# Feed-forward weights split once and kept, expert weights split once into memory, and an expert turn with gate/up ahead of down

**Trace summary.** One profiled execution on the slowest core, in us unless ns is written; L12 is line 12 of the kernel. 1 busy time (PEld: TensorE's weight loads), 2 busy tenths in 40 slices (PEclk: granted clock), 3 DMA queues, 4 the chain that ended last, 5 costly groups with the idle time before them and its releaser, 6 DMA issues. The chain is left out here.

```text
span 3279.3 us, 51583 instructions
## 1 busy us (share of the span) xinstructions
PE 2751.8 (84%) x13056; PEld 2165.7 (66%) x13056; DVE 2139.0 (65%) x2937; ACT 2008.4 (61%) x3911; POOL 1164.8 (36%) x977
## 2 busy tenths in 40 slices
PE   0599979889887999488888879989899894888887
PEld 0477757777775777266666657768687672666665
DVE  9433358678673333588888747657475665888887
ACT  2366647667674665277777556666666552777775
POOL 5344412222233444155555331211313111555554
PEclk9899989999998999699999989999999996999999
DMA  5133211011011332144433220111112000434333
GB/s 161 56 92 92 86 34 37 27 32 34 26 35 56 91 91 69 30 120 123 123 119 121 74 69 26 52 38 35 54 32 63 27 22 27 123 119 122 121 122 113
DMA packets 177671, 237.40 MB, mean 72 GB/s; under 512 B 21405, under 2 KB 111645, under 8 KB 177181
## 3 DMA queue, kind: packets, MB, share of 16 engines
q1 hardware_dynamic: 175456, 230.64, 23.6%
q10 hardware_dynamic: 2176, 6.29, 0.5%
HBM read 227.91 MB, written 8.95 MB: 72 GB/s over the span
## 5 line engine op out<-in xcount | busy, mean ns | idle before, releaser
L615 POOL TENSOR_TENSOR acted_f<-acted_f,w_all_f 128x512 f32<-128x512 f32 x254 | 329.1, 1295 | 527.6 <-ACT acted_f L698 303.8
L735 DVE TENSOR_TENSOR gu_low_f<-gu_raw_f,gu_high_f 128x256 fp32r<-128x256 f32 x381 | 384.6, 1034 | 160.4 <-ACT gu_high_f L689 158.7
L1152 POOL TENSOR_TENSOR wi_low_a<-w_in_a,wi_high_a 128x256 fp32r<-128x256 f32 (+1 forms) x98 | 101.7, 1038 | 525.3 <-ACT wi_high_a L1391 525.3
L1422 ACT ACTIVATE probs_a<-probs_a,minus_peak_a 128x256 f32<-128x256 f32 (+1 forms) x512 | 239.2, 470 | 26.7 <-DVE minus_peak_a L1568 26.7
L1152 POOL TENSOR_TENSOR wo_low_a<-w_out_a,wo_high_a 128x256 fp32r<-128x256 f32 x128 | 120.7, 943 | 352.8 <-ACT wo_high_a L1396 352.8
L512 DVE TENSOR_TENSOR prod_f<-acted_f,banks 128x512 f32<-128x512 f32 x128 | 88.0, 688 | 227.7 <-ACT acted_f L491 227.7
L649 PE MATMUL bank<-h_high_f,dn_high_f 128*128 128x512 f32 x254 | 110.4, 435 | 119.4 <-DVE h_low_f L750 119.4
L640 PE MATMUL banks<-xn_low_f,gu_high_f 128*128 128x512 f32 x508 | 199.2, 392 | 0.0
L639 PE MATMUL banks<-xn_high_f,gu_high_f 128*128 128x512 f32 x508 | 198.9, 392 | 0.0
L641 PE MATMUL banks<-xn_high_f,gu_low_f 128*128 128x512 f32 x508 | 198.4, 391 | 0.0
L417 POOL TENSOR_TENSOR gu_low_f<-gu_raw_f,gu_high_f 128x512 fp32r<-128x512 f32 x128 | 171.7, 1343 | 73.2 <-ACT gu_high_f L481 73.2
(11 more groups left out here) (292 smaller groups left out, 8839.1 us busy)
## 6 DMA issues: line engine op xcount, KB each, us to landing
gu_raw_f<-in_ffn_gu SPq DMA_DIRECT2D x381, 128.0 KB, 2.0
gu_raw_f<-ffn_weights SPq DMA_DIRECT2D x128, 256.0 KB, 2.6
w_all_f<-combine_rows SPq DMA_DIRECT2D x127, 256.0 KB, 3.6
dn_raw_f<-in_ffn_down SPq DMA_DIRECT2D x127, 256.0 KB, 3.5
dn_raw_f<-ffn_weights SPq DMA_DIRECT2D x128, 128.0 KB, 2.0
w_out_a<-in_attn_o SPq DMA_DIRECT2D x128, 128.0 KB, 2.1
w_qk_a<-in_attn_qk SPq DMA_DIRECT2D x64, 256.0 KB, 2.6
w_in_a<-in_attn_q SPq DMA_DIRECT2D x66, 128.0 KB, 2.0
```

The source lines that it names most:

```text
L615: nc.gpsimd.tensor_tensor(acted[i][z].unsqueeze(1), acted[i][z].unsqueeze(1), w_all[z, bass.ds(n & 1, 1)], ALU.mult).then_inc(weighted[i], 1)
L735: nc.vector.tensor_tensor(gu_low[j][:], gu_raw[j][:], gu_high[j][:].bitcast(F32), ALU.subtract).then_inc(gu_split[j], 1)
L1152: nc.gpsimd.tensor_tensor(low, raw, high.bitcast(F32), ALU.subtract).then_inc(done, 1)
L1422: last = nc.scalar.activation(row, row, ACT.Exp, bias=minus_peak[b][:, i, s:s + 1], accum_out=total[b][:, i, s:s + 1])
```

**Old kernel.**

| what | before |
|---|---|
| time, median of 3 | 3286.71 us |
| the profiled execution: its time, its span | 3281.14 us, 3279.3 us |
| granted TensorE clock, mean | 0.956 |
| TensorE busy | 2751.8 us (84%), 13056 matmuls |
| VectorE busy | 2139.0 us (65%) |
| ScalarE busy | 2008.4 us (61%) |
| GpSimd busy | 1164.8 us (36%) |
| moved by DMA | 237.40 MB, mean 72 GB/s |

**Task.**

```python
x = x + 0.5 * L0_ffn(layernorm(x))
x = x + L0_attn(layernorm(x))
x = x + 0.5 * L0_ffn(layernorm(x))
x = x + 0.5 * L1_ffn(layernorm(x))
x = x + L1_attn(layernorm(x))
x = x + 0.5 * L1_ffn(layernorm(x))

# L0_ffn: Wg, Wu, Wd dequantised from 4-bit codes and scales
inter = gelu(xt @ Wg.T) * (xt @ Wu.T)
out = inter @ Wd.T
# L1_ffn: combine holds each token's weight for its 6 experts, 0 for the others
g, u = einsum('th,ehm->etm', xf, gate_w), einsum('th,ehm->etm', xf, up_w)
eo = einsum('etm,emh->eth', silu(g) * u, down_w)
out = einsum('te,eth->th', combine, eo) + silu(xf @ sh_gate_w) * (xf @ sh_up_w) @ sh_down_w
```

**Modification.** Dense layer: each of the 16 tiles' weights is loaded and split once per run, into tiles that stay in SBUF for all 4 chunks. The next chunk's first two gate/up tiles stand ahead of the last two downs of a chunk. In chunks 1 to 3, each of the 16 tiles also carries one step that loads two pieces of expert weights (256 KB), splits them on ScalarE and VectorE, and stores high and low part (512 KB) to device memory. Expert layer: a turn loads five pieces that are already split (256 KB each), three for gate/up and two for down, each into a single buffer, and splits nothing but its own activations. Turn n+1's three gate/up tiles stand ahead of down_head and down_tail of turn n. Every block of ScalarE names its function table once ahead of its loops.

```diff
-def feed_forward(nc, k, tag, rows, w_gu, w_dn, func):
+def feed_forward(nc, k, tag, w_gu, w_dn, func, expert_raw, expert_split):
...
+        gu_high, gu_low = one("gu_high", [P, T0, 2 * HID], F32R), one("gu_low", [P, T0, 2 * HID], F32R)
+        dn_high, dn_low = one("dn_high", [P, T0, HID], F32R), one("dn_low", [P, T0, HID], F32R)
+        ex_raw, ex_split = two("ex_raw", [P, 2, PIECE]), two("ex_split", [P, 2, 2, PIECE], F32R)
...
+                expert_load(0)
+                expert_load(1)
+                for s in range(per_run):
+                    expert_store(s)
+                    if s + 2 < per_run:
+                        expert_load(s + 2)
...
             @block.tensor
...
+                def chunk(c, more=True):
+                    for t in range(2, T0):
+                        gate_up(c, t)
+                        down(c, t - 2)
+                    for t in range(2):
+                        if more:
+                            gate_up(c + 1, t)
+                        down(c, T0 - 2 + t)
...
             @block.scalar
             def _(act):
+                nc.scalar.preload_act_table(func)
...
+                for t in range(3):
+                    split_weights(t)
+                for t in range(T0):
+                    activate(0, t)
+                    if t + 3 < T0:
+                        split_weights(t + 3)
+                    h_high_part(0, t)
+                with act.Fori(1, NCH) as c:
+                    for t in range(T0):
+                        activate(c, t)
+                        expert_high(c, t)
+                        h_high_part(c, t)
...
-def experts(nc, k, tag, w_gu, w_dn, w_rows):
+def experts(nc, k, tag, w_split, w_rows):
...
-        gu_raw, gu_high, gu_low = ([sb(f"{name}{j}", [P, KT, P], dt) for j in range(3)] for name, dt in
-                                   (("gu_raw", F32), ("gu_high", F32R), ("gu_low", F32R)))
-        dn_raw = sb("dn_raw", [P, 2, 2, HID])
-        dn_high, dn_low = sb("dn_high", [P, 2, HID], F32R), sb("dn_low", [P, 2, HID], F32R)
+        gu = [sb(f"gu{j}", [P, 2, KT, P], F32R) for j in range(3)]
+        dn = [sb(f"dn{i}", [P, 2, HID], F32R) for i in range(2)]
...
+                def gate_up_piece(j, e, n):
+                    sp.wait_ge(gu_done[j], n)
+                    sp.dma_start(gu[j][:].rearrange("p i k z -> p i (k z)").bitcast(F32), w_split[e, j]
+                                 ).then_inc(gu_in[j], 16)
+
+                def down_piece(i, n):
+                    e = sp.snap(last_expert, min_val=0, max_val=EX - 1)
+                    sp.wait_ge(down_done[i], n)
+                    sp.dma_start(dn[i][:].bitcast(F32), w_split[e, 3 + i]).then_inc(dn_in[i], 16)
...
                     with pe.Fori(1, number - 1) as h:
-                        gate_up(first + h + 1, c, (0, 1))
+                        gate_up(first + h + 1, c)
                         down_head(first + h)
-                        gate_up(first + h + 1, c, (2,))
                         down_tail(first + h)
...
+                with act.Fori(first + 1, last + 1) as n:
+                    gates(n, 0)
+                    h_high_part(n - 1, 1)
+                    h_high_part(n, 0)
+                    gates(n, 1)
+                h_high_part(last, 1)
...
+                def turn(n, alone=False, added=None):
+                    if not alone:
+                        h_low_part(n - 1, 1)
                     product(n, 0)
-                    if more:
-                        gu_low_part(n + 1, 2)
-                    product(n, 1)
                     if added:
                         add_chunk(*added)
                     h_low_part(n, 0)
-                    h_low_part(n, 1)
+                    product(n, 1)
```

More of the change, by code:

```diff
@@ L37 @@
 HALF, TAIL = P // 2, MI - P
+PIECE, PIECES = 256, 5
+SPLIT_STEPS = 2 * (NCH - 1) * T0
 PAIRS_AT, FIRST_AT = (SHARED // MI + NE) * NCH, (SHARED // MI + NE) * NCH + NCH
@@ L372, in feed_forward, with turn @@
     C0 = NCH * run + 1
[L373 to L378, removed]
+    per_run = (NCH - 1) * T0
+    def turn(c, t):
+        return 1 + (NCH * run + c) * pairs + t // 2
     with ExitStack() as ctx:
[L381 to L385, removed]
+        one = lambda name, shape, dt=F32: ctx.enter_context(nc.sbuf_tensor(f"{name}_{tag}", shape, dt))
+        two = lambda name, shape, dt=F32: [one(f"{name}{i}", shape, dt) for i in range(2)]
+        gu_high, gu_low = one("gu_high", [P, T0, 2 * HID], F32R), one("gu_low", [P, T0, 2 * HID], F32R)
+        dn_high, dn_low = one("dn_high", [P, T0, HID], F32R), one("dn_low", [P, T0, HID], F32R)
+        gu_raw, dn_raw = two("gu_raw", [P, 2 * HID]), two("dn_raw", [P, HID])
+        acted, prod = two("acted", [P, CH]), two("prod", [P, CH])
+        h_high, h_low = two("h_high", [P, CH], F32R), two("h_low", [P, CH], F32R)
+        ex_raw, ex_split = two("ex_raw", [P, 2, PIECE]), two("ex_split", [P, 2, 2, PIECE], F32R)
@@ L386, in feed_forward @@
         y = [k.bank[0], k.bank[1]]
[L387 to L390, removed]
+        gate, up = [k.bank[2 + i] for i in range(2)], [k.bank[4 + i] for i in range(2)]
+        sem, sems = lambda name: k.sem(f"{name}_{kind}"), lambda name: k.sems(f"{name}_{kind}")
@@ L398, in _ @@
             def _(sp):
[L399 to L411, removed]
+                k.prime(sp, gu_done, acted_done, prod_done, h_high_done, h_split, down_done, y_added)
@@ new lines, in _, with expert_load @@
+                k.prime(sp, ex_stored, by=16)
+                for t in range(T0):
+                    b, before = t % 2, pairs * run + t // 2
+                    if t >= 2:
+                        sp.wait_ge(weights_split, 2 * (T0 * run + t - 1))
+                    sp.dma_start(gu_raw[b][:], w_gu[t]).then_inc(gu_in[b], 16)
+                    sp.dma_start(dn_raw[b][:], w_dn[t]).then_inc(dn_in[b], 16)
+                def expert_load(s):
+                    b, before = s % 2, per_run // 2 * run + s // 2
+                    if before:
+                        sp.wait_ge(ex_low_done[b], before)
+                    sp.dma_start(ex_raw[b][:], expert_raw[per_run * run + s]).then_inc(ex_in[b], 16)
@@ new lines, in expert_store @@
+                def expert_store(s):
+                    b, before = s % 2, per_run // 2 * run + s // 2
+                    sp.wait_ge(ex_low_done[b], before + 1)
+                    sp.dma_start(expert_split[per_run * run + s], ex_split[b][:].bitcast(F32)).then_inc(ex_stored[b], 16)
+                expert_load(0)
[4 more added lines that the diff above has]
+                        expert_load(s + 2)
@@ L413, in _ @@
+                for b in range(2):
+                    sp.wait_ge(ex_stored[b], 16 * ((per_run // 2) * (run + 1) + 1))
             @block.gpsimd
             def _(pool):
[L415 to L434, removed]
+                for t in range(T0):
+                    b = t % 2
+                    pool.wait_ge(weights_high, 2 * (T0 * run + t) + 1)
+                    nc.gpsimd.tensor_tensor(gu_low[:, t], gu_raw[b][:], gu_high[:, t].bitcast(F32),
+                                            ALU.subtract).then_inc(weights_split, 1)
+                    pool.wait_ge(weights_high, 2 * (T0 * run + t) + 2)
+                    nc.gpsimd.tensor_tensor(dn_low[:, t], dn_raw[b][:], dn_high[:, t].bitcast(F32),
+                                            ALU.subtract).then_inc(weights_split, 1)
@@ L436, in _, with gate_up @@
             @block.tensor
             def _(pe):
-                def gate_up(n, b, c):
-                    pe.wait_ge(gu_split[b], n + 1)
+                def gate_up(c, t):
+                    b, n, cols = t % 2, turn(c, t), bass.ts(c, CH)
+                    pe.wait_ge(weights_split, 2 * (T0 * run + t) + 1)
                     pe.wait_ge(prod_done[b], n)
-                    cols = bass.ts(c, CH)
-                    for out, at in ((gate[b], 0), (up[b], 2 * rows)):
+                    for out, at in ((gate[b], 0), (up[b], HID)):
@@ L443, in gate_up @@
                         for kt in range(KT):
[L444 to L447, removed]
+                            w = slice(at + kt * P, at + kt * P + P)
@@ L448, in gate_up, with down @@
+                            nc.tensor.matmul(out[:], gu_high[:, t, w], k.xn_high[:, kt, cols], start=kt == 0, stop=False)
+                            nc.tensor.matmul(out[:], gu_high[:, t, w], k.xn_low[:, kt, cols], start=False, stop=False)
+                            last = nc.tensor.matmul(out[:], gu_low[:, t, w], k.xn_high[:, kt, cols], start=False,
                                                     stop=kt == KT - 1)
                     last.then_inc(gu_done[b], 1)
-                def down(n, b, start=False, final=False):
-                    pe.wait_ge(dn_split[b], n + 1)
+                def down(c, t):
+                    b, n = t % 2, turn(c, t)
+                    pe.wait_ge(weights_split, 2 * (T0 * run + t) + 2)
@@ L453, in down @@
```

(135 more changed lines are left out.)

81 lines of the change are left out of this document (41 added, 40 removed).

**Forecast.** The prediction took TensorE to bound the dense chunks, and VectorE, 84% busy with the first down waiting for it, the expert turns. Its sum was 3286.7 - 108 - 17 - 10 = 3150 us, range 3108 to 3192 in 8 cases of 10.

**After the run.** New time over old: 0.9624, so faster.

The changed kernel took 3160.9 us, the median of 4 runs (3156.29 to 3173.14), beside 3285.26 us (3283.8 to 3290.82) of the kernel before in the same comparison. The ratio is 0.9624, with a 95% interval of 0.9594 to 0.9654: 124 us or 3.8% faster.

The account below looks back on a forecast made before the run.

Parts of the forecast that it names:

- the turn ends slightly above TensorE's floor of 6.4 us, held by the tail bank's ring at 6.5 to 6.7 us: Expert turn: 28 matmuls take 6.4 us; reuse of the tail bank holds it at 6.65 us instead of 7.5.
- 0.6 + 0.6 + 0.26 + 1.29 + 0.69 + 2.9: Expert turn: h_high, tail's gate, hop, GpSimd's step, product, then 12 matmuls with drain; claimed 6.5 to 6.7 us.
- 127 turns x 0.85 us = 108 us: Expert runs: each of 127 turns falls from 7.5 to 6.65 us, a gain of 108 us.
- about 3 us at each of six inner borders, 17 us: Dense layer: the next chunk's first tiles are multiplied before this chunk's last down, gaining 17 us over six borders.
- elsewhere, 10 us: Outside the expert turns and dense borders: earlier table loads and shorter starts, an allowance of 10 us.
- transfers behind one another, a turn of 8 us: Expert turn: single-buffered split pieces queue, landings exceed 7 us, kernel about 3325 us; chance of slower 0.04.
- The landing of 2.6 us: Expert turn's loads: a 256 KB piece lands in 2.6 us where it has about 5.

**Why the prediction was right, and where its terms were off.**

The forecast was 3150 us with a range of 3108 to 3192; 3160.9 us was measured. The direction and the mechanism were right, three terms of the sum were not.

Main cause of the 124 us: the weights' splits left the expert turn. The two expert runs took 943 us before, with a turn of about 7.55 us, and 850 us after, with a turn of 6.73 us. With nothing but ScalarE's tables loaded once they took 926 us and the turn still 7.37 us, so the tables account for 18 us. With the splits gone but TensorE's old order they took 862 us, 64 us less than with tables alone. The other 12 us are the new order's, by one trace of each, and only in this arrangement of the queue.

The splits' price was not that VectorE was 84% busy: nearly the same instructions in another order left VectorE 74% busy and made the turn 8.07 us. It lay in the ring that set the turn of 7.37 us: the tail's gate, a copy (0.42 us on ScalarE) and a subtraction (1.35 us on VectorE) of the next turn's weights, the tail's product, h_low (the subtraction that makes the low part of the activations), down_head and the next tail tile. Most of the 1.77 us on weights ran beside GpSimd's multiplication of the gate, which the product needs too and which ended only 0.29 us ahead of the subtraction; and h_low took 1.03 us beside GpSimd's own split, where it takes 0.69 us in the changed turn. Together 0.63 us, and 7.37 - 0.63 = 6.74 us is the length of the changed turn. This is an estimate from rows: no run took the splits out and left the order of ScalarE and VectorE as it was.

The step "the turn ends slightly above TensorE's floor of 6.4 us, held by the tail bank's ring at 6.5 to 6.7 us" held: 6.72 to 6.75 us were measured, and with the tail's gate moved ahead of h_high on ScalarE, and the tail's product ahead of h_low on VectorE, the turn was 6.40 us and the kernel 3118 us. But the durations that the prediction lists for this ring, 0.6 + 0.6 + 0.26 + 1.29 + 0.69 + 2.9, add up to 6.34 us and not to 6.5 to 6.7. That is below the floor of 6.4 us, with which the forecast would have been about 3120 us. What lifted it to 6.65 us stood on no row, so that it came within 0.08 us is in part luck. The trace shows what was not counted: the twelve matmuls with the drain take 2.96 us and not 2.9, since the successor of the first matmul after a wait starts 0.30 us later instead of 0.23; 0.10 us pass from their end to h_high; ScalarE's two steps take 1.25 us and not 1.2; 0.03 us pass from GpSimd to the product and 0.15 us from the product to TensorE. With the hop of 0.25 us that makes 6.72 us.

The term "127 turns x 0.85 us = 108 us" was mis-sized: 93 us. The mean over all intervals was 7.55 us before and 6.80 after, since around the chunk borders the changed kernel has intervals of 7.0 to 8.3 us, and the prediction set a steady turn against an average one.

The term "about 3 us at each of six inner borders, 17 us" for the dense layer was short: 25 us. With the tables loaded once and nothing else changed the dense runs gained 7 us, as the two loads at each chunk's start (1.28 us each) fell away; the remaining 18 us are the six borders at 3 us. From gate to gate a border took 9.0 us before, 7.7 to 7.9 us with the tables loaded once and 4.2 us at most after, where the median inside a chunk is 4.08 us with the tables loaded once and after. The right mechanism lacked the loads, which the prediction had put into "elsewhere".

The term "elsewhere, 10 us" was too large: about 6 us by the medians. The errors partly cancel: 15 us too much for the turns and 4 too much elsewhere, 8 too little for the dense layer.

The rival with "transfers behind one another, a turn of 8 us" didn't come in the changed order: with the gate moved, turns of 6.40 us ran at a DMA share of 0.80 and 247 GB/s. But it was nearer than the prediction held it. The landing of 2.6 us that it used is the dense layer's, at a DMA share of 0.31; the split pieces took 3.1 to 3.2 us at the median. With TensorE's old order and the same queue, down pieces were issued 3.4 us ahead of their use and took 3.4 us at the median, turns of up to 7.9 us appeared, and the kernel took 3171 us; with the head's down piece issued one place earlier it took 3122 us. The order "all gate/up, then all of down" fitted the queue's order, and cost 43 us elsewhere through the order of ScalarE and VectorE.

**What to carry to other kernels.**

When no engine is full, look for the closed ring: follow one buffer from its reuse back to its reuse, through every in-order stream, and add up the durations. What is taken off a busy engine counts only as far as it stands in that ring and nothing beside it ends as late, and after a change the ring has to be looked for anew, in all streams: moving one step each on ScalarE and VectorE gave -43 us in the changed kernel, and a similar move in the kernel before, with its tables loaded once, +89 us. When the order of consumption is changed, put the queue of loads in the same order, as the first load that waits holds back all behind it.

**What the runs showed of the hardware.**

A VectorE subtraction with two operands in SBUF takes longer while GpSimd works. In the kernel before with tables named once, the same operation on a 128x256 tile took 0.41 us and 1.35 us:

```profile
2979.92 0.41 DVE L739 TENSOR_TENSOR gu_low_f<-gu_raw_f,gu_high_f 128x256 fp32r<-128x256 f32 x1
...
2981.84 1.29 POOL L618 TENSOR_TENSOR acted_f<-acted_f,w_all_f 48x512 f32<-48x512 f32 x1 [2.13 <-ACT acted_f L702]
...
2982.07 1.35 DVE L739 TENSOR_TENSOR gu_low_f<-gu_raw_f,gu_high_f 128x256 fp32r<-128x256 f32 x1 [1.02 <-ACT gu_high_f L693]
```

The second began inside GpSimd's multiplication, which ran from 2981.84 to 2983.13, and ended 0.29 us after that. The Trainium skill says in "SBUF — State Buffer", section "SBUF: two separate sides", that a VectorE operation with two SBUF inputs and a GpSimd operation that reads SBUF take a shared port pair in turn, each for its whole length; by that rule the subtraction is blocked until GpSimd ends, and the trace agrees but for 0.12 us of the 0.41. In the same trace 137 such subtractions of the expert layer began with GpSimd idle and took 0.41 to 0.43 us each. The product, which has one of its inputs in PSUM, took 0.69 us with GpSimd at work or idle. With no weight split left on GpSimd, the changed kernel's 128x512 h_low took 0.69 us in 121 of 127 turns; in the kernel before, 121 of 127 began beside GpSimd and took 1.14 us at the median.

A table load is 1.283 us on ScalarE, but 125 of them (160 us) and those of the dense layer were worth 25 us together in the two layers.
